# Cross-attention and mixture-of-experts block: expert products reordered across steps, last routing cut into pieces

## The chip, the cores and the metric

The kernel runs on one core of a Trainium2 chip. The metric is device time in microseconds (us) from start to end of one launch. The engines are TensorE (PE: matrix products and transposes), VectorE (DVE), ScalarE (ACT), GpSimd (POOL) and SyncE (SP, which here only issues transfers). Each works through its own list of instructions in order; they meet through semaphores.

## What is computed

64 tiles of 128 tokens (width 128) pass a cross-attention with 16 heads over 77 context rows each, and then a mixture of experts:

```python
x = x + xattn(layernorm(x), ctx_768, wq, bq, wk, bk, wv, bv, wo, bo)
h = layernorm(x)
scores = sigmoid(h @ gate_w.T)                 # 64 experts in 8 groups
# best 4 groups by the sum of their two best (scores + bias), then the best 8 experts
rw = 2.5 * scores[chosen] / sum(scores[chosen])
routed = sum_e rw[:, e] * (silu(h @ Wg[e].T) * (h @ Wu[e].T)) @ Wd[e].T   # inner width 88
shared = (silu(h @ Sg.T) * (h @ Su.T)) @ Sd.T                             # inner width 176
out = x + routed + shared
```

All of it is float32.

## The kernel before

The work has two phases. In the attention phase the tiles go through in 16 groups of 4 (`NG`, `G`). Behind the attention each group is normalised (`rows_normed`, ACT), turned (`normed2_across`, PE), given its logits and routed on DVE (`route_scores`, `route_groups`, `route_masked`, `route_top`, `route_pages`, `route_slots`, `route_ended`). Routing gives every token 8 places, its `slots`, in a list of pages of 128 rows, each page belonging to one expert. POOL then scatters the group's rows to these places in DRAM: 32 indirect transfers a group (`scatter`, L471), 512 in all. The pages come in two portions: groups 0 to 11 fill 448 pages, groups 12 to 15 another 192. A table of which page has which expert is written by DVE once for each portion (`table`) and fetched by SP through DRAM (`load_table`, L370 and L373).

In the expert phase 160 steps (`STEPS`) work on 4 pages each; the first 112 steps lie in the first portion. Step j needs the following, all float32:

- SP loads the 4 pages (`load_rows`, L386, ring of 4) and stores the results of an earlier step (`store_rows`, L392). They alternate: load j, store j-5. SP's list runs in iterations of 8 steps; from iteration 3 to 18 each begins with the load of the rows for the shared expert (`load_shared`, L380), which waits until both shared gate/up products of the group before are done.
- PE turns the pages (`turn`, L1303), ACT copies them out of PSUM (`rows_across`, L660).
- PE multiplies by gate and up (`gate_up`, L1312), whose results for 4 pages fill two PSUM banks `PG`, held once. Ahead of it PE reads 4 weight offsets from the table into registers (`read_four`).
- ACT takes the sigmoid (`gate_out`, L666), DVE makes the two products of `inner` (L1044, L1046). These free `PG`.
- PE turns the result (L1332), ACT copies (L675), PE multiplies by the down weights (`down`, L1322), DVE scales into `ring_y` (`scaled`, L1054).

In step j of PE's list the order is: turn j+1, the transposes of step j behind the wait for `inner` of j, gate/up of j+1, down of j. In places q = 1 and 4 of an iteration follow the shared gate/up products (L1341, L1342), in q = 6 the shared down products (L1347). DVE works on the shared results in q = 2, 5 (L1078, L1080) and 7 (L1084). PE's steps are a hardware loop after the first 8; ACT's and DVE's lists are written out.

Beside this POOL gathers each token's 8 result rows back: 8 indirect transfers a tile (`gather`, L487), 512 in all, into a ring of 6 buffers. The gathers of group g begin when the results of 8(g+3) steps are stored, for g of 12 and more 8(g+5) steps. A buffer is filled anew when DVE has combined the tile that was in it six tiles before. `combine` adds the 8 rows up in three halvings (L1062) and adds the scaled sum to the residual (L1065). DVE's list has the combine of tile n in step `BACK_STEP[n]`, or behind the loop where that number is 160 or more. ACT writes the output from there.

The routing of the last group (15) lies in the expert phase: its scores before step 0, the choice after step 0 (`LAST_TOP`), the places after step 3, the table after step 4. SP waits for the end of the attention (`a_res`) before the first load of the expert phase, and for all 512 scatters before the loads of step 24.

Of the kernel before, what the change touches and what calls it, by code (L numbers as in the profile page):

```python
# [59 lines left out]
LAST_TOP, LAST_PLACES, LAST_TABLE = 0, 3, 4  # L60
LAST_RANKS = 2
STEPS = BG
ITERS = STEPS // 8
SHARED_FROM = 3
ZR = 4
# [11 lines left out]
def moe_block(nc, x, ctxt, wq, bq, wk, bk, wv, bv, wo, bo, gatet, gbias, wgt, wut, wdt, sgt, sut, sdt, out):  # L77
    ctx = ExitStack()
    with ctx:
# [61 lines left out]
        b_h = carve(G * I)  # L141
        b_ht = carve(G * P)
# [9 lines left out]
        xn2_t = sb("xn2_t", [P, G * P])  # L152
        stats = sb("stats", [P, 2 * G, 6])
# [142 lines left out]
        BACK_STEP = [30 + -(-23 * (n + 1) // 10) for n in range(NT)]  # L296
# [23 lines left out]
        def _(sp):  # L320
# [84 lines left out]
            sp.wait_ge(a_res, NT)  # L405
# [92 lines left out]
        def _(act):  # L498
# [169 lines left out]
            def expert_step(j):  # L668

                q = j % 8  # L670
                g = j // 8 - SHARED_FROM
                if j + 1 < STEPS:
                    rows_across(j + 1)
                act.wait_ge(p_bht, j + 1)
                nc.scalar.activation(b_ht[0:I, :], PH[0:I, :], ACT.Copy).then_inc(a_bht, 1)  # L675
                if j + 1 < STEPS:
                    gate_out(j + 1, (j + 1) % RING)
                if 0 <= g < NG and q in SH_GATE:
                    act.wait_ge(p_shgu, 2 * g + (SH_GATE.index(q) + 1))
                    nc.scalar.activation(sh_sig[:, :], SHG[0:I, :], ACT.Sigmoid).then_inc(a_shsig, 1)  # L680
# [9 lines left out]
            rows_normed(NG - 1)  # L690
            normed2_out(NG - 1)
            logits_out(NG - 1)
            gate_out(0, 0)
            for j in range(STEPS):
                expert_step(j)
                for g in range(NG):
                    if BACK_STEP[G * g + G - 1] + 2 == j:
                        store(G * g, G)
            for g in range(NG - 1):
                if BACK_STEP[G * g + G - 1] + 2 >= STEPS:  # L700
                    store(G * g, G)
# [5 lines left out]
        def _(dve):  # L707
# [76 lines left out]
            def route_scores(g):  # L784

                dve.wait_ge(a_es1, g + 1)
                v.reciprocal(score[:, :, :], tmp[:, :, :])
                drain()
                v.tensor_tensor(choice[:, :, :], score[:, :, :],
                                gbias_sb[:, :].rearrange("p (a e) -> p a e", a=1).to_broadcast([P, G, E]), ALU.add)  # L790
                drain()

            def route_groups(g):
# [8 lines left out]
                drain()  # L802
                v.tensor_tensor(lo2[:, :, :], lo2[:, :, :], mid2[:, :, :], ALU.max)
# [10 lines left out]
            def route_masked(g):  # L814
# [11 lines left out]
                drain()  # L826
                cg = choice[:, :, :].rearrange("p u (g k) -> p (u g) k", k=EG)
# [5 lines left out]
            def route_top(g):  # L833

                for u in range(G):
                    v.max(top8[:, u, :], masked[:, u, :])
                drain()
                for u in range(G):
# [4 lines left out]
                drain()  # L843

# [11 lines left out]
            def route_pages(g):  # L856
# [10 lines left out]
                drain()  # L867
                v.tensor_tensor_scan(ends[:, :], ones_e[:, 0:E], fresh[:, :], 0.0, ALU.mult, ALU.add)
# [11 lines left out]
            def route_slots(g):  # L880
# [7 lines left out]
                drain()  # L888
                v.tensor_tensor(tmp2[:, :, :], tmp2[:, :, :], chosen[:, :, :], ALU.mult)
# [6 lines left out]
                v.tensor_scalar(slots[:, g, :, :], places[:, :, :], -1.0, None, ALU.add).then_inc(d_slots, 1)  # L896

# [29 lines left out]
            def slot(g, u, p, new=True, two=True, three=True, tokens=True, stats_of=3,  # L927
# [13 lines left out]
                if u == 0 and top_of:  # L941
                    route_masked(g - 2)
                    route_top(g - 2)
                    route_sum(g - 2)
# [81 lines left out]
            slot(NG, 2, 0, new=False, two=False, tokens=False)  # L1026
            route_scores(NG - 1)
            route_groups(NG - 1)
# [10 lines left out]
            h_v = b_h.rearrange("p (b u w) -> p b u w", b=2, u=2)  # L1039

            def inner(j, r):

                dve.wait_ge(a_bsig, j + 1)
# [12 lines left out]
            def combine(n):  # L1056

                dve.wait_ge(s_back[n % BACK_RING], 16 * K * (n // BACK_RING + 1))
# [9 lines left out]
            def expert_step(j):  # L1068
# [5 lines left out]
                scaled(j)  # L1074
# [12 lines left out]
            inner(0, 0)  # L1087
            for j in range(STEPS):
                expert_step(j)
                if j == LAST_TOP:  # L1090
                    route_masked(NG - 1)
                    route_top(NG - 1)
                if j == LAST_PLACES:
                    route_pages(NG - 1)
                    route_slots(NG - 1)
                if j == LAST_TABLE:
                    route_ended(NG - 1)
                    table(1)
                    route_sum(NG - 1)
                    drain()  # L1100
                    out_scales()
                for n in range(NT):
                    if BACK_STEP[n] == j:
                        combine(n)
            for n in range(NT):
                if BACK_STEP[n] >= STEPS:
                    combine(n)

        @block.tensor
        def _(pe):  # L1110
# [205 lines left out]
            def down(j):  # L1316
# [4 lines left out]
                for u in range(G):  # L1321
                    last = mm(PY[:, u * D:(u + 1) * D], b_ht[0:I, u * P:(u + 1) * P],  # L1322
# [30 lines left out]
            pe.wait_ge(a_res, NT)  # L1353
            turn(0, 0, 0)
            normed2_across(NG - 1)
            gate_up(0)
            logits(NG - 1)
            def expert_steps(i, shared=True, last=False):

                for q in range(8):  # L1360
                    expert_step(8 * i + q, 2 * i + q // RING, q, i - SHARED_FROM if shared else None,
                                more=not last or q < 7)
# [4 lines left out]
            with pe.Fori(1, SHARED_FROM) as i:  # L1367
                expert_steps(i, shared=False)
            pe.wait_ge(s_tab, 32)
            pe.wait_ge(d_room, NG)  # L1370
            with pe.Fori(SHARED_FROM, SHARED_FROM + NG) as i:
                expert_steps(i)
            expert_steps(ITERS - 1, shared=False, last=True)

# [38 lines left out]
```

## Time and profile before

| | |
|---|---|
| runs of the kernel, median (lowest to highest) | 1467.84 us (1466.01 to 1468.62) |
| the profiled execution, whole | 1468.25 us |
| its span, first to last instruction | 1466.5 us |
| mean granted TensorE clock | 0.956 of full speed |
| busy: PE / DVE / ACT / POOL | 1195.2 / 920.0 / 654.1 / 989.9 us |
| POOL instructions | 1045, of which 512 scatters and 512 gathers |
| moved over the span | 222.69 MB, mean 152 GB/s |

The rows further down are read like this. "Idle before" is the time for which the engine stood before the instruction, with what ended it; "issue" is a wait for nothing that the profile shows. A number behind x is how many instructions a row merges. PE rows are matrix products, PEld rows their weight loads. Full TensorE clock is 2.4 GHz, and 0.50 stands for 1.2 GHz.

### The profile page before, as it was taken

The page shows a single profiled execution, that of the slowest core. Times are in us where ns is not written, and L with a number is a line of the kernel's source. Part 1 is how long each engine was busy: PE and PEld are TensorE (multiplying, and loading weights), DVE is VectorE, ACT ScalarE, POOL GpSimd, SP SyncE. Part 2 cuts the span into 40 slices and gives each one's busy share as a digit, 9 for nine tenths or more (in the row PEclk, how much of TensorE's full clock was granted, in tenths as well). Part 3 has the DMA queues.
Part 4 walks back from the last instruction along what each step waited for, and adds up shares of the span by engine and source line. Part 5 has one row for each costly group of instructions (what it writes and reads, how often), then busy time and mean ns, then how long its engine had stood idle before and what let it go on. Part 6 is the DMA issues. An engine that isn't in the chain of part 4 may idle for free.

```text
span 1466.5 us, 35381 instructions
## 1 busy us (share of the span) xinstructions
PE 1195.2 (82%) x12256; PEld 930.5 (63%) x12257; DVE 920.0 (63%) x2741; ACT 654.1 (45%) x1374; POOL 989.9 (67%) x1045
## 2 busy tenths in 40 slices
PE   6989988888888888947888888888888888888800
PEld 3656666666666665637767777777777777777700
DVE  5467777877877776866434556565655555656621
ACT  5656666666666655422433333333333333333300
POOL 1017677777777777777756777777777677457775
PEclk9999999999999999978999999999999999999955
DMA  9953333333333392134656666666666666556521
GB/s 311 244 137 118 114 122 122 122 122 122 122 121 121 115 287 70 61 103 138 183 158 169 173 181 181 179 179 177 174 173 180 170 171 172 156 155 184 164 74 48
DMA packets 244545, 222.69 MB, mean 152 GB/s; under 512 B 24811, under 2 KB 200288, under 8 KB 244064
## 3 DMA queue, kind: packets, MB, share of 16 engines
q1 hardware_dynamic: 200218, 145.20, 33.5%
q0 software_dynamic: 32768, 67.17, 16.2%
q10 hardware_dynamic: 11430, 8.67, 2.0%
q8 instruction: 72, 1.18, 0.3%
q14 instruction: 57, 0.47, 0.1%
HBM read 95.11 MB, written 125.83 MB: 151 GB/s over the span
## 4 chain that ended last, share of the span: by engine, by line
PE 33%; POOL 28%; DVE 15%; issue 13%; ACT 6%; DVEq 3%; DMA 1%; POOLq 0%; SPq 0%
POOL routed_rows L471 22%; PE banks L1312 11%; DVEq L712 3%; PE banks L1322 3%; PE banks L1332 3%; DVE arena L1046 2%; DVE arena L1044 2%; PE banks L1145 2%; POOL route_space L487 2%; POOL rows_space L487 2%; ACT arena L666 2%; POOL arena L487 2%; ACT arena L660 2%; PE banks L1165 2%; PE banks L1347 2%
## 5 line engine op out<-in xcount | busy, mean ns | idle before, releaser
L471 POOL DMA_INDIRECT routed_rows<-rows_space,slots x512 | 492.9, 963 | 252.5 <-issue 251.3
L1312 PE MATMUL banks<-wall,arena 128*128 x1280 | 240.8, 332 | 42.8 <-issue 25.0
L1044 DVE TENSOR_TENSOR arena<-arena,banks 128x352 f32<-128x352 f32 x160 | 83.2, 520 | 285.2 <-ACT arena L666 282.7
L1312 PEld LDWEIGHTS banks<-wall,arena 128*128 128x128 f32 x1280 | 198.1, 194 | 82.1 <-issue 82.0
L487 POOL DMA_INDIRECT arena<-expert_out,slots x176 | 169.0, 960 | 95.5 <-issue 52.1
L564 ACT ACTIVATE arena<-banks 77x512 f32<-77x512 f32 x256 | 137.9, 588 | 186.3 <-PE banks L1165 173.4
L487 POOL DMA_INDIRECT route_space<-expert_out,slots x176 | 168.6, 958 | 60.4 <-issue 53.6
L660 ACT ACTIVATE arena<-banks 128x512 f32<-128x512 f32 x160 | 95.6, 597 | 218.6 <-PE banks L1303 216.0
L487 POOL DMA_INDIRECT rows_space<-expert_out,slots x160 | 154.6, 966 | 51.4 <-issue 48.1
L1322 PE MATMUL banks<-wall,arena 88*128 x1280 | 172.2, 278 | 1.3 <-ACT arena L675 0.8
L1322 PEld LDWEIGHTS banks<-wall,arena 88*128 88x128 f32 x1280 | 163.0, 193 | 4.7 <-issue 3.8
L666 ACT ACTIVATE arena<-banks 128x356 f32<-128x356 f32 x160 | 74.8, 467 | 182.4 <-PE banks L1312 182.4
L1332 PE MATMUL banks<-ident,arena 128*88 128x128 f32 x640 | 101.8, 282 | 62.3 <-DVE arena L1046 61.8
L772 DVE TENSOR_REDUCE row_min<-banks 128x8 f32<-128x616 f32 x128 | 101.6, 794 | 70.5 <-PE banks L1145 68.5
L1165 PE MATMUL banks<-arena 64*77 64x128 f32 x2048 | 139.7, 276 | 5.4 <-ACT arena L564 5.4
L1165 PEld LDWEIGHTS banks<-arena 64*77 64x77 f32 x2048 | 118.2, 146 | 31.5 <-issue 12.9
L675 ACT ACTIVATE arena<-banks 88x512 f32<-88x512 f32 x160 | 94.4, 590 | 66.7 <-PE banks L1332 63.3
L1332 PEld LDWEIGHTS banks<-ident,arena 128*88 128x88 f32 x640 | 65.7, 124 | 88.3 <-DVE arena L1046 87.6
L1145 PE MATMUL banks<-arena 64*128 64x308 f32 x512 | 103.0, 479 | 12.6 <-DVE row_min L772 12.6
L1054 DVE TENSOR_TENSOR arena<-banks,arena 128x512 f32<-128x512 f32 x160 | 109.3, 683 | 3.5 <-PE banks L1322 2.1
L1303 PE MATMUL banks<-ident,arena 128*128 128x128 f32 x640 | 97.4, 275 | 5.2 <-DMA arena<-routed_rows 5.2
L1303 PEld LDWEIGHTS banks<-ident,arena 128*128 128x128 f32 x640 | 77.1, 142 | 23.5 <-issue 21.4
(171 smaller groups left out, 1803.5 us busy)
## 6 DMA issues: line engine op xcount, KB each, us to landing
routed_rows<-zeros SPq DMA_DIRECT2D x20, 2048.0 KB
arena<-routed_rows SPq DMA_DIRECT2D x160, 256.0 KB
expert_out<-arena SPq DMA_DIRECT2D x160, 256.0 KB
routed_rows<-rows_space,slots POOLq DMA_INDIRECT x512
normed_t<-xn_t ACTq DMA_DIRECT2D x16, 256.0 KB
arena<-normed_t SPq DMA_DIRECT2D x16, 256.0 KB
out<-xres ACTq DMA_DIRECT2D x15, 256.0 KB, 2.5
wall<-in_Wg SPq DMA_DIRECT2D x1, 2816.0 KB
```

Of the source, the lines that this page charges most:

```text
L471: nc.gpsimd.indirect_dma_start(out=routed_rows, out_offset=bass.IndirectOffsetOnAxis(ap=slots[:, g, u, k:k + 1], axis=0), in_=rows[r][:, u ...
L487: nc.gpsimd.indirect_dma_start(out=back_ring[b][:, k * D:(k + 1) * D], out_offset=None, in_=expert_out[0:steps * G * P, :], in_offset=bass ...
L564: nc.scalar.activation(probs_t[0:SK, i * 512:(i + 1) * 512], T[b][0:SK, :], ACT.Exp, scale=-1.0).then_inc(a_exp, 1)
L660: nc.scalar.activation(b_xt, PX, ACT.Copy).then_inc(a_bx, 1)
L1044: v.tensor_tensor(h_v, b_sig[r][:, :, :, 0:I], PG[:, :, :, 0:I], ALU.mult)
L1054: v.tensor_tensor(ring_y[r], PY.rearrange("p (u d) -> p u d", d=D), sc, ALU.mult).then_inc(d_by, 1)
L1145: last = mm(banks[:, b, 0:QH * SK], q_t[p][rws, h, u * P:(u + 1) * P], k_bd[p][rws, h, u, :, :].rearrange("r j k -> r (j k)"), start=True, ...
L1165: last = mm(T[b][0:SK, j * P:(j + 1) * P], k_bd[p][rws, x, u, j, :], q_t[p][rws, x, u * P:(u + 1) * P], start=True, stop=True)
L1303: last = nc.tensor.transpose(PX[:, u * P:(u + 1) * P], rin[r][:, u, 0:D], ident[:, :])
L1312: last = mm(banks[:, u // 2, (u % 2) * WGU:(u % 2 + 1) * WGU], b_xt[:, u * P:(u + 1) * P], wflat[:, bass.ds(ex[u], WST)][:, 0:WGU], start= ...
L1322: last = mm(PY[:, u * D:(u + 1) * D], b_ht[0:I, u * P:(u + 1) * P], wflat[0:I, bass.ds(ex[u], WST)][:, WGU:WST], start=True, stop=True)
L1332: last = nc.tensor.transpose(PH[0:I, u * P:(u + 1) * P], b_h[:, u * I:(u + 1) * I], ident[:, :])
```

## The change

Six things are done together.

1. PE's step j now runs: gate/up of j+1, turn j+2, transposes of step j, down of j-1. ACT's step j: sigmoid of j+1, copy of turn j+2, copy of the transposes of j. DVE's step j: `inner` of j+1, then `scaled` of j-1. `b_h` and `b_ht` get a second buffer each, in attention tiles that are free by then.
2. The last group's routing is divided: its normalisation comes ahead of step 0, ACT's normed rows, transposed rows and exponentials go to steps 0, 1 and 2, PE's transposes, logits and ranks to the ends of steps 1, 2 and 9, and DVE's part into 15 pieces, mostly one a step, in steps 0 to 17. The places are done in step 13, the table in step 15. Some functions are only divided (`route_scores` into `route_inverse` and `route_choice`, and so on).
3. SP's wait for the second portion's scatters stands ahead of step 112 instead of step 24. PE's wait for the second table stands ahead of iteration 13 instead of 3.
4. SP's wait ahead of the first loads is for the last scores product (`p_st`) instead of `a_res`; PE's wait for `a_res` is gone.
5. `combine` is divided: the widest halving in step `BACK_STEP[n]`, the rest a step later.
6. `BACK_STEP[n]` is 36 plus 2.5 steps a tile (rounded up) instead of 30 plus 2.3. Output stores follow by 3 steps instead of 2.

```diff
-        BACK_STEP = [30 + -(-23 * (n + 1) // 10) for n in range(NT)]
+        BACK_STEP = [36 + -(-25 * (n + 1) // 10) for n in range(NT)]
...
             load_table(0, 0, PORTION_PAGES[0])
-            sp.wait_ge(a_res, NT)
+            sp.wait_ge(p_st, 2 * NT)
...
             load_table(1, PORTION_PAGES[0], PAGES)
             sp.wait_ge(s_norm, 16 * NG)
+            expert_loads(SHARED_FROM)
+            with sp.Fori(SHARED_FROM + 1, FIRST_STEPS // 8) as i:
+                expert_loads(i)
             for r in range(ROWS_RING):
                 sp.wait_ge(s_scat[r], 16 * G * K * NG // ROWS_RING)
-            expert_loads(SHARED_FROM)
-            with sp.Fori(SHARED_FROM + 1, SHARED_FROM + NG) as i:
+            with sp.Fori(FIRST_STEPS // 8, SHARED_FROM + NG) as i:
                 expert_loads(i)
...
# ACT, expert_step(j)
                 if j + 1 < STEPS:
-                    rows_across(j + 1)
+                    gate_out(j + 1, (j + 1) % RING)
+                if j + 2 < STEPS:
+                    rows_across(j + 2)
                 act.wait_ge(p_bht, j + 1)
-                nc.scalar.activation(b_ht[0:I, :], PH[0:I, :], ACT.Copy).then_inc(a_bht, 1)
-                if j + 1 < STEPS:
-                    gate_out(j + 1, (j + 1) % RING)
+                nc.scalar.activation(b_ht[j % 2][0:I, :], PH[0:I, :], ACT.Copy).then_inc(a_bht, 1)
...
             rows_across(0)
-            rows_normed(NG - 1)
-            normed2_out(NG - 1)
-            logits_out(NG - 1)
             gate_out(0, 0)
+            rows_across(1)
             for j in range(STEPS):
                 expert_step(j)
+                if j == LAST_ROWS:
+                    rows_normed(NG - 1)
+                if j == LAST_NORMED:
+                    normed2_out(NG - 1)
+                if j == LAST_LOGITS:
+                    logits_out(NG - 1)
...
# DVE
+            def fold(n, halves):
+
                 part = back_ring[n % BACK_RING]
-                for half in (4, 2, 1):
+                for half in halves:
                     w = half * D
                     v.tensor_tensor(part[:, 0:w], part[:, 0:w], part[:, w:2 * w], ALU.add)
                     drain()
+
+            def combine_first(n):
+
+                dve.wait_ge(s_back[n % BACK_RING], 16 * K * (n // BACK_RING + 1))
+                fold(n, (4,))
+
+            def combine_rest(n):
+
+                part = back_ring[n % BACK_RING]
+                fold(n, (2, 1))
...
                 if j + 1 < STEPS:
                     inner(j + 1, (j + 1) % RING)
-                scaled(j)
+                if j > 0:
+                    scaled(j - 1)
...
+                if j == 3:
+                    route_inverse(NG - 1)
+                if j == 4:
+                    route_choice(NG - 1)
+                    route_pairs(NG - 1)
...
+                if j == 13:
+                    route_numbers(NG - 1)
+                if j == 14:
                     route_ended(NG - 1)
+                if j == 15:
                     table(1)
...
# PE
-            def expert_step(j, lap, q, i, more=True):
-
-                if more:
-                    turn(j + 1, lap if q % RING < RING - 1 else lap + 1, (q + 1) % RING)
+            def expert_step(j, lap, q, i, more=2, first=False):
+
+                if more > 0:
+                    gate_up(j + 1)
+                if more > 1:
+                    turn(j + 2, lap, (q + 2) % RING)
                 pe.wait_ge(d_bh, j + 1)
+                wait(pe, a_bht, j)
                 for u in range(G):
-                    last = nc.tensor.transpose(PH[0:I, u * P:(u + 1) * P], b_h[:, u * I:(u + 1) * I], ident[:, :])
+                    last = nc.tensor.transpose(PH[0:I, u * P:(u + 1) * P], b_h[q % 2][:, u * I:(u + 1) * I],
+                                               ident[:, :])
                 last.then_inc(p_bht, 1)
-                if more:
-                    gate_up(j + 1)
-                down(j)
+                if not first:
+                    down(j - 1, (q - 1) % 2)
```

## Rows read from the trace of the kernel before

**Rows 1.** Page, the chain that ended last: shares of the span by line

```profile
POOL routed_rows L471 22%; PE banks L1312 11%; DVEq L712 3%; PE banks L1322 3%; PE banks L1332 3%; DVE arena L1046 2%; DVE arena L1044 2%; PE banks L1145 2%; POOL route_space L487 2%; POOL rows_space L487 2%; ACT arena L666 2%; POOL arena L487 2%; ACT arena L660 2%; PE banks L1165 2%; PE banks L1347 2%
```

**Rows 2.** Timeline of POOL: start, length, instruction, [idle before]; last scatter, gathers

```profile
756.61 0.95 POOL L471 DMA_INDIRECT routed_rows<-rows_space,slots  x1 [0.31 <-issue]
773.09 0.98 POOL L487 DMA_INDIRECT arena<-expert_out,slots  x1 [15.53 <-DMA expert_out<-arena]
...
1295.20 0.94 POOL L487 DMA_INDIRECT arena<-expert_out,slots  x1 [26.93 <-DMA expert_out<-arena]
...
1456.14 0.94 POOL L487 DMA_INDIRECT route_space<-expert_out,slots  x1 [0.30 <-issue]
```

**Rows 3.** Line L487, all gathers: POOL's idle time before them, us and times

```profile
  DMA expert_out<-arena: 45.0, 7
  DVE xres L1065: 8.5, 3
```

**Rows 4.** Lines L471 and L896: count, ns min/median/max, first and last start in us

```profile
L471 POOL DMA_INDIRECT routed_rows<-rows_space,slots x512: 954/958/1272, 102.7 to 756.6; - x171
L896 DVE TENSOR_SCALAR slots<-places x16: 180/181/431, 101.4 to 684.3; 128x32 int32<-128x32 f32 x16
```

**Rows 5.** Timeline of one step without shared work, PE and DVE

```profile
806.48 1.46 PE L1312 MATMUL banks<-wall,arena 128*128 x8 [0.16 <-issue]
807.78 1.06 PE L1322 MATMUL banks<-wall,arena 88*128 x8
808.48 0.52 DVE L1044 TENSOR_TENSOR arena<-arena,banks 128x352 f32<-128x352 f32 x1 [1.66 <-ACT arena L666]
808.67 0.60 PE L1303 MATMUL banks<-ident,arena 128*128 128x128 f32 x4
809.51 0.68 DVE L1054 TENSOR_TENSOR arena<-banks,arena 128x512 f32<-128x512 f32 x1
809.65 0.64 PE L1332 MATMUL banks<-ident,arena 128*88 128x128 f32 x4 [0.38 <-DVE arena L1046]
810.45 1.46 PE L1312 MATMUL banks<-wall,arena 128*128 x8 [0.17 <-issue]
```

**Rows 6.** Timeline of PE around shared products of one iteration

```profile
863.01 1.02 PE L1341 MATMUL banks<-arena,sg_w 128*88 128x512 f32 x2
...
864.73 0.60 PE L1303 MATMUL banks<-ident,arena 128*128 128x128 f32 x4
865.17 0.60 PE L1332 MATMUL banks<-ident,arena 128*88 128x128 f32 x4
...
875.14 0.60 PE L1303 MATMUL banks<-ident,arena 128*128 128x128 f32 x4
```

**Rows 7.** Timeline of DVE in the same iteration: shared work, then a combine

```profile
855.55 0.67 DVE L1078 TENSOR_TENSOR arena<-arena,banks 88x512 f32<-88x512 f32 x1
...
856.90 1.57 DVE L1062 TENSOR_TENSOR rows_space<-rows_space 128x512 f32<-128x512 f32 x3
858.55 0.35 DVE L1065 SCALAR_TENSOR_TENSOR xres<-rows_space,out_scale,xres 128x128 f32<-128x128 f32 x1
```

**Rows 8.** Timeline of SP's transfers: second table; first load of an iteration

```profile
746.34 0.37 SPq L370 DMA_DIRECT2D page_words<-t_exp_i  x1
756.97 0.26 SPq L373 DMA_DIRECT2D tile_exp<-page_words  x1
...
865.72 0.37 SPq L386 DMA_DIRECT2D arena<-routed_rows  x1
```

**Rows 9.** Chain that ended last, in order of time: start, us, what

```profile
759.61 3.75 DMA arena<-routed_rows
...
799.51 1.79 PE banks L1347 x16
...
1321.65 1.79 PE banks L1347 x16
```

**Rows 10.** Timeline of PE and ACT where the phases meet

```profile
636.04 0.39 PE L1191 MATMUL banks<-wo_sb,ao_t 128*128 128x128 f32 x2
...
652.76 1.28 ACT L666 ACT_TABLE_LOAD   x1
```

More of the change, by code:

```diff
@@ L64 @@
 SHARED_FROM = 3
+FIRST_STEPS = PORTION_PAGES[0] // G
+assert FIRST_STEPS % 8 == 0
 ZR = 4
@@ L791, in route_scores, with route_pairs @@
                 drain()
-            def route_groups(g):
+            def route_scores(g):
+                route_inverse(g)
+                route_choice(g)
+            def route_pairs(g):
                 cg = choice[:, :, :].rearrange("p u (g k) -> p (u g) k", k=EG)
@@ L812, in route_groups, with route_taken @@
                 drain()
-            def route_masked(g):
+            def route_groups(g):
+                route_pairs(g)
+                route_best(g)
+            def route_taken(g):
                 for u in range(G):
@@ L831, in route_masked, with route_highest @@
                 drain()
-            def route_top(g):
+            def route_masked(g):
+                route_taken(g)
+                route_mask(g)
+            def route_highest(g):
                 for u in range(G):
@@ L837, in route_top, with route_chosen @@
                 drain()
+            def route_chosen(g):
                 for u in range(G):
@@ L843, in route_top @@
                 drain()
+            def route_top(g):
+                route_highest(g)
+                route_chosen(g)
             def route_sum(g):
@@ L943, in slot @@
                     route_top(g - 2)
-                    route_sum(g - 2)
+                    if new:
+                        route_sum(g - 2)
                 if u == 1 and pages_of:
@@ L1025, in _ @@
             slot(NG, 1, 0, new=False)
-            slot(NG, 2, 0, new=False, two=False, tokens=False)
-            route_scores(NG - 1)
-            route_groups(NG - 1)
+            dve.wait_ge(a_res, NT)
+            tile_stats(NT - 1, G - 1)
             def out_scales():
@@ L1103, in _ @@
                     if BACK_STEP[n] == j:
-                        combine(n)
+                        combine_first(n)
+                    if BACK_STEP[n] + 1 == j:
+                        combine_rest(n)
+            scaled(STEPS - 1)
             for n in range(NT):
                 if BACK_STEP[n] >= STEPS:
-                    combine(n)
+                    combine_first(n)
+                if BACK_STEP[n] + 1 >= STEPS:
+                    combine_rest(n)
         @block.tensor
@@ L1314, in gate_up, with down @@
                 last.then_inc(p_bgu, 1)
-            def down(j):
+            def down(j, half):
                 ex = read_four(mybir.EngineType.PE, j * G)
@@ L1352, in _ @@
             pe.wait_ge(s_tab, 16)
-            pe.wait_ge(a_res, NT)
             turn(0, 0, 0)
-            normed2_across(NG - 1)
             gate_up(0)
-            logits(NG - 1)
+            turn(1, 0, 1)
             def expert_steps(i, shared=True, last=False):
                 for q in range(8):
-                    expert_step(8 * i + q, 2 * i + q // RING, q, i - SHARED_FROM if shared else None,
-                                more=not last or q < 7)
+                    expert_step(8 * i + q, 2 * i + (q + 2) // RING, q, i - SHARED_FROM if shared else None,
+                                more=min(2, 7 - q) if last else 2, first=isinstance(i, int) and i == 0 and q == 0)
+                    if isinstance(i, int) and i == 0 and q == LAST_NORMED:
+                        normed2_across(NG - 1)
+                    if isinstance(i, int) and i == 0 and q == LAST_LOGITS:
+                        logits(NG - 1)
                     if isinstance(i, int) and 8 * i + q == LAST_RANKS:
@@ L1366, in _ @@
             expert_steps(0, shared=False)
-            with pe.Fori(1, SHARED_FROM) as i:
+            expert_steps(1, shared=False)
+            with pe.Fori(2, SHARED_FROM) as i:
                 expert_steps(i, shared=False)
+            pe.wait_ge(d_room, NG)
+            with pe.Fori(SHARED_FROM, FIRST_STEPS // 8 - 1) as i:
+                expert_steps(i)
             pe.wait_ge(s_tab, 32)
-            pe.wait_ge(d_room, NG)
-            with pe.Fori(SHARED_FROM, SHARED_FROM + NG) as i:
+            with pe.Fori(FIRST_STEPS // 8 - 1, SHARED_FROM + NG) as i:
                 expert_steps(i)
             expert_steps(ITERS - 1, shared=False, last=True)
+            down(STEPS - 1, (STEPS - 1) % 2)
 _NAMES = ["x", "ctx_768", "wq", "bq", "wk", "bk", "wv", "bv", "wo", "bo", "gate_w", "gate_bias",
```

65 lines of the change are left out of this document (45 added, 20 removed).

## Prediction

> **What bounds the kernel now.** I read the page's chain first [rows 1]: its largest line is not a product but POOL's scatters, 22% of the span. Then I read POOL's own instructions in order. The scatters run from 102.7 to 756.6 us, 1.28 us apart, whatever the other engines do [rows 4]. The gathers run from 773.09 to 1456.14 [rows 2]; their last ends at 1457.1. Of these 684.0 us POOL spent 45.0 - 15.5 = 29.5 waiting for stored results and 8.5 for DVE's combines [rows 2, 3]. So 512 gathers are 646.0 us of POOL's own time, 1.262 us each. POOL is thus taken from 102.7 to 1457.1 us but for 15.5 + 29.5 + 8.5 us; behind it 9.4 us remain (last landing, last combine, last store).
>
> The three waits say what POOL is late for. The 15.5 us before the first gather are for the results of 24 steps. 26.9 us at 1295 are for the results of 136 steps, which the first gather of group 12 needs [rows 2]. 8.5 us are for buffers. All three hang on the pace of the expert steps. It is 37.3 us for 8 steps: 14 iterations between the first and the last row of L1347, (1321.65 - 799.51) / 14 [rows 9].
>
> So there is a floor that no expert order moves. If POOL never waits after the last scatter, the gathers run from 757.6 + 0.3 to 1403.9, and the span ends 9.4 later, at 1413.3. Around the span lie 1468.25 - 1466.5 = 1.75 us: 1415.0 us. The profiled execution is 0.4 us over the median of the runs, which I neglect.
>
> **The order of the products.** In a plain step gate/up starts at 806.48 and the transposes are released at 809.65 by DVE; next gate/up starts at 810.45 [rows 5]. So 3.17 us are the chain of product, sigmoid and two DVE products, and 0.80 us are transposes and the reading of the weight offsets, since gate/up stands behind the transposes. `PG` stays single, so in the new order gate/up j+2 still waits for `inner` of j+1: 3.17 us stay. The 0.80 go, because transposes, turn and down now fill the chain. PE's own work must fit: 1.30 for gate/up, 0.89 for down [rows 5], 0.44 each for turn and transposes [rows 6], 3.07 in all. It fits by 0.1. The register reads now stand behind down's products in PE's list, ahead of the wait, and these cover them; without that cover they cost at least the 0.16 us of idle "issue" seen now [rows 5], and at most the whole 0.80. I take 3.25, since gate/up starts with a weight load behind a wait; the bounds are 3.17 and 3.97.
>
> Steps with shared products are PE's: 863.01 to 864.73 is 1.72 us [rows 6] for q = 1 and 4, so 3.07 + 1.72 = 4.79; the 1.79 us for q = 6 [rows 9] give 4.86. One iteration: 5 x 3.25 + 2 x 4.79 + 4.86 = 30.7 us.
>
> DVE comes next. `inner` starts 2.00 us after gate/up (808.48 - 806.48) [rows 5], and the next one is due at 3.25 + 2.00 = 5.25. `scaled` now waits for a down that ends some 3.25 after gate/up and takes 0.7, so DVE is free at about 3.9 and 1.35 us of room remain. A combine is 1.57 + 0.35 = 1.92 us [rows 7]; divided, about 0.7 and 1.25 (estimate by widths). Each half fits the room; undivided it would not. But in q = 2 and 5 the shared work takes 1.35 (855.55 to 856.90) [rows 7] and fills the room, so a half there delays the next gate/up by its whole length. Four halves come in 5 steps, 0.78 us on average: 2 x 0.78, and 0.2 for q = 7, is 1.8. With combines an iteration is 32.5 us.
>
> **The loads.** SP alternates load j and store j-5. `scaled` comes a step later and turn a step earlier, so every load loses two steps of lead. An ordinary load keeps about two steps and a bit (some 7 us). The tight one is the first of each iteration, behind `load_shared`, which waits for the shared products of q = 4. Now the products end with 864.73, the load is issued at 865.72 [rows 6, 8], and its turn comes at 875.14 [rows 6], 9.4 us after issue, without a wait. In the new order its turn stands in q = 6 behind gate/up: 3.25 + 0.8 + 1.3 = 5.35 after the products, 4.35 after issue. How long a load takes while gathers run, this trace doesn't show. It bounds it: 3.75 us in a moment when SP had several transfers queued [rows 9], and no more than the 9.4 above. I take the nearest, 3.75 to 4.8, and charge 0.5 us an iteration. That makes 33.0 us, 4.12 a step instead of 4.66.
>
> The Trainium skill, in the page "DMA: Bandwidth & Descriptors", section "Latency and other measured facts", gives HBM access 0.2 us on average and 2 us at high load. By that, as an estimate, a load would land up to 1.8 us later than the 3.75 of the row, at 5.55: 1.2 us late in each iteration, which makes 33.7 us instead of 33.0; the row alone doesn't show it, since there the load came with several others.
>
> **Start and routing.** Without `a_res` ahead of them and with rows already loaded, turn 0 can follow the attention's last product, which ends at 636.4 [rows 10]. Turn, copy, gate/up at the low clock, table load (1.28) [rows 10], sigmoid and `inner` put the first `inner` at about 644. The first steps may run at the low clock: 4.3 each for three. Exponentials now stand between sigmoids, two more table loads in ACT's list, 2.56 us, say 4 us with the wait. Routing pieces of 1 to 1.9 us against 1.35 of room: 3.4 a step. So step 13 starts at 644 + 13 + 4 + 34 = 695, and its places are done by 701. POOL reaches group 15's scatters 32 x 1.28 = 41 us before 757.6, at 716.6 [rows 2, 4]. 15 us in hand: no cost. At the low clock throughout (2 x 3.07 = 6.1 a step) they would be done at some 732, 15 us late.
>
> Behind step 23 SP fetches the table, 746.34 to 756.97, 10.6 us [rows 8]; the lead was enough for most of that and no longer is: 10.6 + 3.75 against some 7 us to the turn, 8 us of stall. Step 24 starts at 695 + 11 x 3.4 + 8 = 740 or so (I use 743), and its predecessors are stored by 750. The first gather can follow the last scatter, with 8 us in hand. The 15.5 us go. Waiting for the second portion's scatters later costs and gains nothing itself: SP had the table's 10.6 us to wait there anyway.
>
> **Combines.** Steps 24 to 38 have no combine: 743 + 15 x 3.85 = 801 at step 39. Tile 0 is combined at the end of step 40, at about 810; POOL wants its buffer for tile 6 at 757.9 + 6 x 10.09 = 818.5. Per tile DVE's plan takes 2.5 x 4.12 = 10.30 us, POOL 10.09. The 8.5 us in hand are used up after 40 tiles; at tile 47 POOL is about 1.5 us late. Step 160 is reached at 801 + 113 x 4.12 + 8 x 3.4 = 1293, step 136 at about 1200, 40 us before POOL wants it. The 26.9 us go. The sum is the floor and some waits for buffers: 1415 + 3 = 1418 us.
>
> **Rivals.** When the steps are slower than POOL, the end follows them: the loop holds combines up to tile 47 or 48, POOL can be at most 6 tiles ahead, so about 10 tiles (101 us) with 9.4, 1.75 and 3 us for the last combine remain behind step 160: T = T160 + 115. With the old plan (30 plus 2.3 steps a tile) the loop held them up to tile 55 and 8 were left; so the later plan makes slow steps dearer.
>
> *Steps in between.* The iteration's first load takes 5 to 7 us instead of 3.75 to 4.8, each us beyond 4.35 being lost in 14 iterations, or DVE's pieces cost more: 4.2 to 4.45 a step, T160 = 1304 to 1331, 1419 to 1446 us. For it: the 0.1 us by which PE fits, and the load that isn't seen. Places 15 us late would give 1430 as well. (The page's rule above, as an estimate, ends at its lower side, 4.21 a step and 1420 us.)
>
> *Slower.* The first load of an iteration lands 8.4 us or more after its issue. That costs 4.1 us in each of 14 iterations, a step is 4.64, T160 = 1352 and the time 1467; at 9.4 us it is 4.76 and 1481. The row of 9.4 excludes no more than that. Against it: 3.75 in a busy moment.
>
> *The order gains little,* because the register reads aren't covered and the wait moves from the transposes to gate/up: 4.5 to 4.64 a step, 1452 to 1467.
>
> **How the numbers follow.** Floor with small waits, 1409 to 1424: 0.58. In between, up to 1446, late slots among it: 0.27. Little gain: 0.05, of which 0.02 within 0.2% of the median, about what a measurement can tell from no change. Slower by the loads: 0.07. Below 1409, if POOL's instructions come closer: 0.03. Predicted 1418; range 1409 to 1448. Faster 0.91, same 0.02, slower 0.07.
>
> **What would show it.** First gather right behind the last scatter; no wait of 27 us before tile 48; waits for L1065 small; PE's transposes without a wait and gate/up waiting for L1046 instead; iterations of 33 us between L1347 rows. Turns that wait for loads in q = 6 would show the second rival, a first gather after 765 a wrong start, and POOL's instructions further apart than 1.27 us a wrong floor.

## The result, and the profile after

The changed kernel takes 1419.26 us (median, 1416.63 to 1420.77); the kernel before, run beside it, 1466.92 us. The ratio is 0.9673, with a 95% interval of 0.9654 to 0.9691. The prediction was 1418, 1409 to 1448. The profiled execution took 1419.62 us, 1417.9 of them the span.

POOL's gathers come first again, this time grouped by their line: form and count with the shortest, median and longest duration in ns and the first and last start in us; then POOL's idle time before them (us, times) and what ended it.

```profile
L492 POOL DMA_INDIRECT arena<-expert_out,slots x176: 940/944/1438, 759.1 to 1387.0; - x176
L492 POOL DMA_INDIRECT route_space<-expert_out,slots x176: 940/944/1462, 779.2 to 1407.5; - x176
L492 POOL DMA_INDIRECT rows_space<-expert_out,slots x160: 940/944/1466, 799.1 to 1367.0; - x160
its engine sat idle before it (us, times) until:
  issue: 155.1, 509
  DVE xres L1124: 0.6, 2
  DMA expert_out<-arena: 0.3, 1
```

Where [rows 3] had 45.0 and 8.5 us of waiting, 0.3 and 0.6 are left. They are three waits, none longer than POOL's usual gap. All other idle time is "issue", some 0.30 us between two instructions, which stands in every run here. In POOL's timeline (start, length, instruction, idle time before it) the scatters go straight over into the gathers:

```profile
757.88 0.95 POOL L476 DMA_INDIRECT routed_rows<-rows_space,slots  x1 [0.31 <-issue]
759.14 0.98 POOL L492 DMA_INDIRECT arena<-expert_out,slots  x1 [0.30 <-issue]
...
1246.15 0.95 POOL L492 DMA_INDIRECT arena<-expert_out,slots  x1 [0.30 <-DMA expert_out<-arena]
...
1407.51 0.94 POOL L492 DMA_INDIRECT route_space<-expert_out,slots  x1 [0.30 <-issue]
```

From 102.7 us to 1408.45 POOL never waits for more than 0.3 us. The 15.5 us before the first gather and the 26.93 us before group 12 [rows 2] are gone. What lies behind the last gather is 1417.9 - 1408.45 = 9.4 us, as before.

The expert steps end long before. The shared down products, grouped by line as above, and the last routed product, from PE's timeline:

```profile
L1439 PE MATMUL banks<-sd_w,arena x256: 273/275/276, 767.7 to 1247.8; 88*128 88x128 f32 x128
```

```profile
1277.54 1.15 PE L1411 MATMUL banks<-wall,xn 88*128 x8 [0.98 <-DVE arena L1104]
```

An iteration of 8 steps takes 31.9 us, by the first products of the 16 groups, (1246.14 - 767.68) / 15, instead of 37.3. PE is done at 1278.7; before it was at 1392.05 + 1.15 = 1393.2. So the products end 114.5 us earlier and the kernel 48 us. The table of two stretches shows both regimes: stretch and its length; busy us and count of PE, PEld, DVE, ACT, POOL; PE's granted clock; DMA share; GB/s.

```profile
800.00:1250.00 450.00, 427.54 (x3049) 382.99 (x3048) 307.07 (x587) 183.98 (x366) 341.89 (x355) 1.00 0.70 198
...
1290.00:1418.00 128.00, 0.00 (x0) 0.00 (x0) 21.86 (x50) 0.00 (x0) 89.81 (x95) 0.50 0.20 57
```

In the first PE is busy for 95% of the time and POOL for 76%; yet POOL, whose 0.30 us gaps don't count as busy, sets the end. In the second PE has nothing left and POOL still has 95 gathers.

The page's chain tells another story, and is worth a warning:

```profile
PE 50%; DVE 21%; POOL 9%; issue 8%; DVEq 6%; ACT 5%; DMA 2%; POOLq 0%; SPq 0%
```

It gives half of the span to PE. The same chain in order of time (start, us, what) shows why:

```profile
1243.66 2.39 DMA expert_out<-arena
...
1407.51 2.45 DMA route_space<-expert_out,slots
```

Going back from the last gather, it stays on POOL as far as 1246.15, the one gather that the profile puts down to a stored result, 0.30 us after its predecessor, that is with no loss at all. There it leaves POOL for the store and then follows PE to the start. That gather is the first of group 12 and needs the results of 136 steps. The store of the last of these, counted in SP's list, was issued long before:

```profile
1192.46 0.40 SPq L395 DMA_DIRECT2D expert_out<-arena  x1
```

So the store at 1243.66 is a later one, which the gather didn't need; the results had been on their way for 1246.15 - 1192.46 = 53.7 us. A view that follows the last releaser can leave the engine that sets the time at a wait that cost nothing; POOL's own timeline settles it.

### The profile page after: what moved, and what is told of

Same layout as the page of the kernel before. It is cut to its first block, busy times and chain, and to the rows that moved or that the text cites. A ratio compares the mean times of both kernels' runs of the same rounds, so it can differ in the third digit from the quotient of the medians.

```text
span 1417.9 us, 35497 instructions
## 1 busy us (share of the span) xinstructions
PE 1153.5 (81%) x12256; PEld 936.9 (66%) x12257; DVE 929.1 (66%) x2741; ACT 639.6 (45%) x1376; POOL 992.4 (70%) x1045
## 4 chain that ended last, share of the span: by engine, by line
PE 50%; DVE 21%; POOL 9%; issue 8%; DVEq 6%; ACT 5%; DMA 2%; POOLq 0%; SPq 0%
PE banks L1401 12%; PE banks L1411 8%; DVEq L721 6%; PE banks L1392 4%; PE banks L1424 4%; PE banks L1234 4%; POOL arena L492 3%; PE banks L1254 3%; POOL route_space L492 3%; DVE row_min L781 3%; PE banks L1270 3%; PE banks L1214 2%; POOL rows_space L492 2%; ACT arena L542 2%; PE banks L1433 2%
## 5 line engine op out<-in xcount | busy, mean ns | idle before, releaser
L1401 PE MATMUL banks<-wall,arena 128*128 x1280 | 231.7, 324 | 34.5 <-DVE arena L1096 14.9
L1401 PEld LDWEIGHTS banks<-wall,arena 128*128 128x128 f32 x1280 | 196.7, 191 | 71.2 <-issue 71.2
L492 POOL DMA_INDIRECT arena<-expert_out,slots x176 | 169.3, 962 | 53.7 <-issue 52.7
L1254 PEld LDWEIGHTS banks<-arena 64*77 64x77 f32 x2048 | 119.0, 147 | 32.5 <-issue 16.5
L1094 DVE TENSOR_TENSOR arena<-arena,banks 128x352 f32<-128x352 f32 x80 | 41.7, 521 | 91.4 <-ACT arena L671 90.4
L1392 PEld LDWEIGHTS banks<-ident,arena 128*128 128x128 f32 x640 | 80.6, 142 | 10.4 <-DMA arena<-routed_rows 8.8
L1411 PE MATMUL banks<-wall,xn 88*128 x640 | 85.8, 277 | 1.0 <-DVE arena L1104 1.0
L1411 PE MATMUL banks<-wall,arena 88*128 x640 | 84.8, 275 | 0.2 <-issue 0.2
L1094 DVE TENSOR_TENSOR xn_t<-arena,banks 128x352 f32<-128x352 f32 x80 | 41.6, 520 | 64.2 <-ACT arena L671 62.8
L1411 PEld LDWEIGHTS banks<-wall,xn 88*128 88x128 f32 x640 | 78.6, 194 | 1.6 <-issue 1.5
L1411 PEld LDWEIGHTS banks<-wall,arena 88*128 88x128 f32 x640 | 78.0, 192 | 0.4 <-issue 0.4
```

The costliest lines, as they stand in the source:

```text
L492: nc.gpsimd.indirect_dma_start(out=back_ring[b][:, k * D:(k + 1) * D], out_offset=None, in_=expert_out[0:steps * G * P, :], in_offset=bass ...
L1254: last = mm(T[b][0:SK, j * P:(j + 1) * P], k_bd[p][rws, x, u, j, :], q_t[p][rws, x, u * P:(u + 1) * P], start=True, stop=True)
L1392: last = nc.tensor.transpose(PX[:, u * P:(u + 1) * P], rin[r][:, u, 0:D], ident[:, :])
L1401: last = mm(banks[:, u // 2, (u % 2) * WGU:(u % 2 + 1) * WGU], b_xt[:, u * P:(u + 1) * P], wflat[:, bass.ds(ex[u], WST)][:, 0:WGU], start= ...
L1411: last = mm(PY[:, u * D:(u + 1) * D], b_ht[half][0:I, u * P:(u + 1) * P], wflat[0:I, bass.ds(ex[u], WST)][:, WGU:WST], start=True, stop=True)
```

## Experiments

All changes below are made in the changed kernel, unless another is named. The theory: POOL's 1024 indirect transfers are the floor, and the new order serves only to get POOL out of its waits. The rivals: the floor is not POOL's; or a single part (pieces, divided sums, later plan, late wait) brings what the order seems to bring.

**Is POOL the end?** Half of the gathers were left out: four of the eight experts of each token aren't fetched or summed.

```
-   for k in range(K):            # gather
+   for k in range(K // 2):
-   dve.wait_ge(s_back[...], 16 * K * ...);        fold(n, (4,))
+   dve.wait_ge(s_back[...], 16 * (K // 2) * ...)
```

> The changed kernel with 4 instead of 8 gathers a tile: the other four experts' results of each token are left out, and with them the widest halving; 256 gathers, 323 us of POOL's time, less. Theory (POOL's instructions are the end): the end falls to what the steps and the 10 tiles behind them give, 1275 + 3 + 10 x 5.05 + 11 = 1340 us. Rival (the loop and a fixed tail of 115 us set the end): 1390 us or more.

Measured: 1330.94 us (1329.66 to 1332.23), ratio 0.9066 [0.9047, 0.9085]. POOL's idle time before its gathers:

```profile
  DVE xres L1123: 231.9, 44
  issue: 66.4, 207
  DMA expert_out<-arena: 25.6, 5
```

POOL now waits for the combines, 231.9 us, and the end follows the steps: the last product ends at 1270.5, the span at 1327.9, with iterations of 31.9 us as in the changed kernel. Leaving out half of the gathers, and with them the widest halving, brings the end 88 us forward at the same pace of steps. So the products don't set the end of the changed kernel, nor does a fixed tail of 115 us behind the steps. The 1331 us are not what the steps would allow with all eight gathers, though: the gathers of the tiles behind the last step are halved too, and the end lies only 57 us behind the last product. With the 117.8 us measured below for a tail of whole tiles, the products of the changed kernel would allow a span of some 1278.7 + 117.8 = 1396 us (an estimate), 21 less than POOL's 1417.9. The time came out 9 us below the expectation.

**The order.** PE, ACT and DVE went back to the order of before (turn of the next step, transposes, gate/up, down of the same step); pieces, plan, early start and late wait stayed.

```
-   gate_up(j + 1); turn(j + 2, ...); <transposes>; down(j - 1, ...)
+   turn(j + 1, ...); <transposes>; gate_up(j + 1); down(j, q % 2)
-   if j > 0: scaled(j - 1)
+   scaled(j)
```

> The changed kernel with the old order of the expert products (turn j+1, transposes j, gate/up j+1, down j; scaling in the same step), all else changed. Theory (the order gives the pace, POOL only then the end): plain steps back at about 3.97 us, an iteration of 8 at 36 to 37 instead of 31.9, step 160 near 1376 and, with the later combine plan, the end 115 us behind it: 1480 to 1495 us, slower than the kernel before. Rival (the gain came from the routing pieces and the late wait, not the order): 1420 to 1435 us.

Measured: 1476.56 us (1470.88 to 1484.15), ratio 1.0063 [1.0033, 1.0092]: 0.6% slower than the kernel before. Shared products by line, POOL's waits, and one of them:

```profile
L1435 PE MATMUL banks<-sd_w,arena x256: 275/275/276, 773.2 to 1325.1; 88*128 88x128 f32 x128
...
  DVE xres L1123: 62.7, 21
  DMA expert_out<-arena: 6.1, 4
```

```profile
1214.02 0.94 POOL L492 DMA_INDIRECT rows_space<-expert_out,slots  x1 [4.13 <-DVE xres L1123]
```

An iteration takes (1325.1 - 773.2) / 15 = 36.8 us, and the wait has moved: POOL hardly waits for results now, but 21 times for a buffer that DVE hasn't summed yet. The later plan ties the combines to steps that come too late. The products end at 1358.8, and the span 117.8 us later; the prediction's rule for slow steps was "T160 + 115".

**The plan of the combines.** The later plan was replaced by that of before, with the new order and then with the old one.

```
-   BACK_STEP = [36 + -(-25 * (n + 1) // 10) for n in range(NT)]
+   BACK_STEP = [30 + -(-23 * (n + 1) // 10) for n in range(NT)]
```

> The changed kernel with the old combine plan (30 plus 2.3 steps a tile). Theory (POOL is the floor): DVE reaches a combine before its gathers have landed, the steps are slowed to POOL's pace (10.1 us in 2.3 steps, 4.39 a step), but POOL never waits: 1417 to 1423 us, first gather at 759. Rival (the later plan is needed): steps held up by the waits also hold up stores and buffers, POOL waits, 1430 us or more.

> The changed kernel with the old order of the expert products and the old combine plan. With the old order and the later plan the last product ended at 1358.8 us and the span 117.8 behind it; in the kernel before the span ended 73.3 behind the last product (1393.2). Theory (with slow steps the plan decides how many tiles are left behind the loop): last product at 1360 to 1372, end 73 behind it, 1435 to 1447 us. Rival (the plan makes no difference, as it made none with the new order): 1470 to 1484 us.

Measured: with the new order 1417.79 us (1414.90 to 1421.94), ratio 0.9653 [0.9630, 0.9675]; with the old one 1431.48 us (1427.95 to 1433.67), ratio 0.9759 [0.9726, 0.9792]. The second, in POOL's timeline:

```profile
1258.68 0.94 POOL L492 DMA_INDIRECT arena<-expert_out,slots  x1 [13.30 <-DMA expert_out<-arena]
```

Together the four say what the order is worth:

| | later plan | plan of before |
|---|---|---|
| new order | 1419 | 1418 |
| old order | 1477 | 1431 |

So the later plan brings nothing with the new order and costs 45 us with the old one. With the new order and the plan of before an iteration takes 34.9 us instead of 31.9, (1291.9 - 768.3) / 15, and the time stays: the pace of the steps doesn't set it. Without the later plan the old order is 12 us behind the floor, and one wait is as large as that: 13.3 us for the results of 136 steps, where [rows 2] had 26.9. Both runs of the old order came out 3 to 4 us below the range expected of them; the theory's side of it held. In the old order with the old plan the first gather starts at 757.9. Its iteration is still 36.7 us, (1322.5 - 771.8) / 15, against 37.3, so 35 of the 48 us come with steps hardly faster than before: the first shared down product starts at 771.8 instead of 799.4, 27.6 us earlier, the last 36.8 us earlier (1322.5 instead of 1359.3).

Where this lead comes from can be read in part. PE's first gate/up product and the fetch of the second table, which SP's list has behind the load of step 23: the product in the kernel before (its fetch is in [rows 8]); both in the old order with the old plan; both in the changed kernel with the last routing in three lumps (see "The small parts"):

```profile
648.26 2.57 PE L1312 MATMUL banks<-wall,arena 128*128 x8
```

```profile
636.76 2.73 PE L1398 MATMUL banks<-wall,arena 128*128 x8 [0.77 <-ACT arena L665]
...
720.23 0.37 SPq L373 DMA_DIRECT2D page_words<-t_exp_i  x1
```

```profile
637.03 2.72 PE L1384 MATMUL banks<-wall,arena 128*128 x8 [0.77 <-ACT arena L665]
...
729.94 0.37 SPq L373 DMA_DIRECT2D page_words<-t_exp_i  x1
```

In the old order with the old plan the steps begin 11.5 us earlier than in the kernel before, and from there to the fetch it is 83.5 us instead of 98.1, 14.6 less. In the changed kernel it is 719.38 - 640.05 = 79.3 us, with lumps 92.9. So with the new order the pieces shorten the first steps by some 14 us, which POOL's scatters hide. That the pieces do the same in the old order is likely but not shown, and the early start was taken out by itself in no run.

**The late wait.** SP's wait for the scatters of the second portion went back to where it was, ahead of the loads of step 24; and, in the kernel before, this wait alone was put late.

```
    sp.wait_ge(s_norm, 16 * NG)
+   for r in range(ROWS_RING):
+       sp.wait_ge(s_scat[r], 16 * G * K * NG // ROWS_RING)
    expert_loads(SHARED_FROM)
...
-   for r in range(ROWS_RING):
-       sp.wait_ge(s_scat[r], 16 * G * K * NG // ROWS_RING)
```

> The changed kernel with SP's wait for all scatters back ahead of step 24. Theory: the table is there at 730 now, but the last scatter lands only at 761, so load 24 is issued 31 us later, the results of step 23 are stored by about 778 and the first gather starts there instead of at 759: 1438 us. Rival, which the prediction held (the late wait neither costs nor gains): 1417 to 1422 us.

> The kernel before with SP's wait for the second portion's scatters moved to step 112 and nothing else. Theory (there the table is fetched by 757 and the scatters have landed by 759, so at most 2 us are to be had): 1464 to 1469 us. Rival (the late wait is worth its 20 us by itself): 1445 to 1450 us.

Measured: early in the changed kernel 1439.09 us (1437.86 to 1440.47), ratio 0.9807 [0.9786, 0.9829]; late in the kernel before 1466.09 us against 1466.65, ratio 0.9995 [0.9980, 1.0009]. SP's transfers and the first gather in the changed kernel with the early wait:

```profile
731.52 0.26 SPq L376 DMA_DIRECT2D tile_exp<-page_words  x1
759.12 0.37 SPq L383 DMA_DIRECT2D arena<-normed_t  x1
759.54 0.43 SPq L389 DMA_DIRECT2D arena<-routed_rows  x1
...
777.30 0.98 POOL L492 DMA_INDIRECT arena<-expert_out,slots  x1 [19.54 <-DMA expert_out<-arena]
```

The same in the changed kernel, where the load doesn't wait for the scatters:

```profile
719.38 0.37 SPq L373 DMA_DIRECT2D page_words<-t_exp_i  x1
730.27 0.26 SPq L376 DMA_DIRECT2D tile_exp<-page_words  x1
...
730.99 0.44 SPq L389 DMA_DIRECT2D arena<-routed_rows  x1
```

The table comes at the same time in both, 730 to 732. With the early wait the load of step 24 then stands until the last scatter, 28.6 us longer, and POOL's first gather is 18.2 us later; the kernel loses 20 us. In the kernel before the table arrives at 756.97 [rows 8], when the scatters end anyway: the same edit is worth nothing there. One wait costs 0 or 20 us, according to what ends beside it.

**The small parts.** Combines undivided, in one step:

```
    if BACK_STEP[n] == j:
        combine_first(n)
-   if BACK_STEP[n] + 1 == j:
        combine_rest(n)
```

> The changed kernel with each combine undivided, in step BACK_STEP. Theory (POOL is the floor, DVE has room): an iteration grows by about 1 us to 33, step 160 comes at about 1296, which is still early enough: 1417 to 1423 us. Rival (the halves are needed, since an undivided combine doesn't fit DVE's room): 2 to 3 us more an iteration, 1430 to 1440 us.

Measured: 1420.03 us (1419.22 to 1421.09), ratio 0.9674 [0.9653, 0.9696]. An iteration takes 32.5 us instead of 31.9, (1255.4 - 767.6) / 15: 0.6 us for what the division was made for, hidden behind POOL. Then DVE's last routing in three lumps (in steps 3, 5 and 6) instead of 15 pieces, with PE's ranks behind step 4 instead of 9:

```
-   if j == 3: route_inverse(NG - 1)
-   if j == 4: route_choice(NG - 1); route_pairs(NG - 1)
-   ...
-   if j == 17: out_scales()
+   if j == 3: route_scores(NG - 1); route_groups(NG - 1); route_masked(NG - 1); route_top(NG - 1)
+   if j == 5: route_pages(NG - 1); route_slots(NG - 1)
+   if j == 6: route_ended(NG - 1); table(1); route_sum(NG - 1); drain(); out_scales()
```

> The changed kernel with DVE's last routing in three lumps (scores to choice after step 3, ranks after step 4, places after step 5, table after step 6). Theory: some 16 us of lumps stall PE, where the pieces cost 2 to 3; step 23 is stored about 14 us later than now (749), so the first gather waits some 4 to 6 us: 1419 to 1427 us. Rival (the pieces are what gives the start): clock and stalls add up, first gather after 775, 1435 us or more.

Measured: 1421.46 us (1418.38 to 1426.68), ratio 0.9685 [0.9656, 0.9714]. SP asks for the second table at 729.9 instead of 719.38, and the first gather starts 1.2 us later, at 760.3, after a wait of 2.3 us where 4 to 6 were expected; POOL's waits for stored results come to 5.6 us in all. Its interval overlaps that of the changed kernel. And all of these at once, that is the new order with early start and late wait, but lumps, undivided combines and the plan of before (the three diffs shown, together):

> The changed kernel with only the new order, the early start and the late wait left: routing in three lumps, combines undivided, old plan. Theory (each of the three is hidden by POOL, alone and together): 1418 to 1426 us, first gather at 759 to 763. Rival (each alone is covered by slack that the others leave, together they aren't): 1430 us or more.

Measured: 1419.13 us (1416.36 to 1422.23), ratio 0.9673 [0.9641, 0.9705]. One row shows where it is tight:

```profile
762.32 0.98 POOL L492 DMA_INDIRECT arena<-expert_out,slots  x1 [4.75 <-DMA expert_out<-arena]
```

Pieces, divided sums and later plan together are worth the 4.75 us of this wait at most, and no difference that the times can tell. None of these versions lies apart from 1419 us on the fast side: what would be faster has to take instructions from POOL.

**The register reads.** Every step took its weights at fixed offsets, those of four experts, so PE's queue has no offset to read.

```
-   ex = read_four(mybir.EngineType.PE, j * G)
-   wflat[:, bass.ds(ex[u], WST)]
+   wflat[:, u * WST:(u + 1) * WST]
```

> The changed kernel with fixed weight offsets, so that PE reads none from the table: every step uses the weights of experts 0 to 3 instead of its pages' own. Theory: the reads cost about 0.3 us behind down; without them a plain step falls from 3.36 to about 3.2 (the chain through PG), an iteration from 31.9 to 30.5 to 31, and the time stays, 1416 to 1421 us, since POOL sets it. Rival (reads are covered): steps stay at 3.36. Rival (the product pace sets the end): 1392 us.

Measured: 1420.07 us (1419.22 to 1420.91), ratio 0.9673 [0.9653, 0.9692]. Three plain steps of PE's timeline without the reads, and two of the changed kernel with them:

```profile
694.85 1.44 PE L1400 MATMUL banks<-wall,arena 128*128 128x177 f32 x8 [0.19 <-DVE xn_t L1096]
...
698.09 1.44 PE L1400 MATMUL banks<-wall,arena 128*128 128x177 f32 x8
...
701.34 1.44 PE L1400 MATMUL banks<-wall,arena 128*128 128x177 f32 x8
```

```profile
701.14 1.46 PE L1401 MATMUL banks<-wall,arena 128*128 x8 [0.16 <-issue]
...
703.73 0.52 DVE L1096 TENSOR_TENSOR arena<-arena,banks 128x352 f32<-128x352 f32 x1
...
704.50 1.46 PE L1401 MATMUL banks<-wall,arena 128*128 x8
```

A step takes 3.24 us without and 3.36 with the reads. With them gate/up starts 704.50 - 704.25 = 0.25 us after the end of the product that it waits for; without them 0.15. So the reads still cost 0.12 us a step, where 0.3 was expected, and the end doesn't move. An iteration takes 31.5 us, (1233.1 - 760.2) / 15, not the 30.5 to 31 expected.

## Why the prediction was right, and where it was not

**The floor: right.** The prediction had 1413.3 for a span without waits, and 3 us of buffer waits on top. The waits were 0.9 us, three of POOL's usual gaps, so they cost nothing. But the scatters ended 1.3 us later (758.8 instead of 757.6), and 512 gathers took 1408.45 - 759.14 = 649.3 us instead of 646.0, 1.268 each. 1413.3 + 1.3 + 3.3 = 1417.9, the span. So the predicted sum was met by POOL's own instructions, and not by the term that was added for buffers; that term was mis-sized, and that it was of a like size was luck.

**What the waits hung on: only in part.** "All three hang on the pace of the expert steps" was the step that failed. With nearly the pace of before, and the rest of the change with its early start and late wait, two of the three are gone (first gather at 757.9, buffer waits 0.9 us) and the third has halved to 13.3 us. What the first of them hung on was how early step 24 comes: 11.5 us of the lead are an earlier first product and 14.6 a shorter way from it to the second table (see "The plan of the combines"). Why the buffer waits went with it no run separates. The pace is needed for the remaining 12 us, and because the change brings a plan that is 45 us dearer for slow steps; that it is dearer was foreseen in the rivals.

**The late wait: wrong.** "Waiting for the second portion's scatters later costs and gains nothing itself" counted on the table's fetch as the cover. That held at the times of before [rows 8], and the kernel before with the late wait shows it; but the change brings the table 27 us forward, to 730.3, and the scatters stay where they are. I took the cover from the trace of before and didn't move it along with the rest of the sum. As the change has the wait late, the number wasn't hurt; had it kept the wait early, I would have forecast 20 us too little.

**A plain step: 3.36 instead of 3.25.** The chain itself is 3.24 instead of 3.17, and 0.12 of the reads show in spite of the products ahead of them, near the lower bound of 0.16. Transposes wait for nothing and gate/up waits for the second DVE product, as foreseen.

**An iteration: 31.9 instead of 33.0.** DVE's delays were put too high. The whole wait of PE for `inner` in 160 steps is in two rows of its waits (engine, line, releaser: us in total, times, longest):

```profile
PE banks L1401 <- DVE arena L1096: 14.9, 15, 2.0
PE banks L1392 <- DMA arena<-routed_rows: 8.0, 1, 8.0
PE banks L1401 <- DVE xn_t L1096: 7.8, 15, 2.3
```

Those of L1401 are 22.7 us in 20 iterations, 1.1 each, where 1.8 stood in the sum, and not all of it comes from the combines. The terms known to have moved, 0.7 less for DVE, 0.5 less for the loads (below) and 0.5 more for five plain steps, make some 0.7 of the 1.1 us; the rest stays open. The row between them is the stall at the second table, 8.0 us, as predicted. The loads' other waits show in the weight loads (PEld) of the turn, ahead of its products: in the other 15 iterations with a shared load it waits twice, 0.20 and 0.28 us. One of the two, in the timelines of SP, PE and PEld:

```profile
1049.40 0.37 SPq L389 DMA_DIRECT2D arena<-routed_rows  x1
...
1051.71 1.46 PE L1401 MATMUL banks<-wall,arena 128*128 x8 [0.16 <-issue]
1053.10 0.42 PEld L1392 LDWEIGHTS banks<-ident,arena 128*128 128x128 f32 x4 [0.20 <-DMA arena<-routed_rows]
1053.10 0.66 PE L1392 MATMUL banks<-ident,arena 128*128 128x128 f32 x4
```

This turn starts 3.70 us after the issue, the other one 3.77; in the 13 iterations without a wait it starts 3.42 to 3.59 us after it, where the prediction had 4.35. So beside gathers, at a DMA share of 0.70, the rows land in time or at most 0.3 us late, after 3.4 to 3.8 us: the turn came earlier than predicted, the load about as early as the nearest row, and hardly any slack is left. The 0.5 us an iteration that I charged fall away; with them the slower rival and most of the case in between. (The slower rival also added its 4.1 us to the 33.0 that hold the 0.5 for the same load, so its 1467 us is some 14 x 0.5 = 7 us too high.) The Trainium skill's 2 us for HBM access at high load ("DMA: Bandwidth & Descriptors", section "Latency and other measured facts") would have put the landing at some 5.55 us by the prediction's estimate; no run here shows it, and the measurement decides.

**Start and routing: right.** First `inner` at 644.09 (644 predicted), the last places at 699.7 (701), stall at the table 8.0 (8); the store of step 23 is issued at 745.80 (stored by 750). The low clock was rarer than assumed: the granted clock is 0.66 between 640 and 645 us, 0.57 between 650 and 654, and 1.00 between these and from 654 to 700; of the first three gate/up products those of 640.05 and 650.03 are long, 2.48 and 2.24 us, and the one between takes 1.46. The first steps were long all the same, 645.42 - 640.05 = 5.4 and 650.03 - 645.42 = 4.6 us where I had 4.3, because gate/up waited 2.0 and 2.3 us for DVE, which had routing, then the last group's normalisation, ahead of `inner`.

**Combines: the one sentence "undivided it would not" fit** was right for a step (0.6 us an iteration) and without weight for the end.

## What to carry to other kernels

Look for an engine that issues at a fixed pace whatever the others do, and add up its instructions with their gaps: that sum was the time here, to within 5 us, though another engine was busy for 95% of the decisive stretch. Below it, a wait is worth what ends beside it: when a change moves one arrival, every wait that it had been covering has to be costed again at the new times. And a plan that ties work to steps is priced together with the steps' pace; with the old order this plan lost 45 us, more than the 35 that the rest of the change gained.

## What the hardware showed unexpectedly

POOL's indirect transfers hardly feel the traffic of the others. The gathers' median is 944 ns at 198 GB/s, as it is when half of them are left out; their mean is 965 to 962 against 943 to 945 there. The longest took 1466 ns. Loads of 512-byte rows that were issued amid them were there after 3.4 to 3.8 us, by the turns that take them up. An offset that PE's queue reads from memory costs time even behind a column of products: some 0.12 us for the offsets of a step.
